# Linear attention over 16 images: the lifted denominators made on ScalarE, with the head, the loads and the tail re-arranged

## The edit

Behind each relu, ScalarE adds the small constant and the scale to the denominators, and VectorE only inverts them; their buffers go from two units to four. The rest: in the head the subtraction for the keys' weights goes to GpSimd, the batch norm's vectors are loaded and rooted later, the first chunk is split in narrower pieces, and the Newton step has three operations; loads of chunks 16 to 23 are issued earlier; for the first image VectorE makes the low part of the query weights; biases are added to fewer chunks at a time; behind the last keys the queries use four banks, the last product uses bank 0, ScalarE and VectorE change their order, and the last output, its addition and its store are halved.

```diff
-            bias_at[slot] = range(due, min(due + 2, slot - 1, NC))
+            bias_at[slot] = range(due, min(due + (2 if slot % NCH in (1, 4) else 1), NC))
...
+    load_at = {2 * (g - FIRST): (g,) for g in range(FIRST, FIRST + NCH)}
+    load_at.update({2 * (g - NCH - 4): (g,) for g in range(FIRST + NCH, XR)})
+    load_at.update({2 * (g - LEAD): (g,) for g in range(XR, NC)})
+    QR = 4
+    SPREAD = 2 * (NC - QLAG)
...
         def ps_q(unit):
-            return ps[:, 4 + unit % 2, :].rearrange("p (n c) -> p n c", n=2)
+            bank = 4 + unit % 2 if unit < SPREAD or unit % QR < 2 else unit % QR
+            return ps[:, bank, :].rearrange("p (n c) -> p n c", n=2)
+        def ps_m(b):
+            return ps_two(7 if b < B - 1 else 0)
+        def ps_last(n):
+            return ps[:, 7 - 7 * n, 0:CH // 2]
...
+        steps = [(0, 0, P), (0, P, CH // 2), (0, CH // 2, CH), (1, 0, CH // 2), (1, CH // 2, CH)]
...
@@ SyncE
+                    for n in range(2):
+                        sp.wait_ge(s_out, H * g + 2 + n)
+                        sp.dma_start(od[b, :, 1, bass.ds(j * CH + n * CH // 2, CH // 2)],
+                                     xs[:, g % XR, 1, n * CH // 2:(n + 1) * CH // 2]).then_inc(s_last, 16)
...
-                if i == 0 and FIRST + s < EARLY:
-                    load(FIRST + s)
-                if i == 0 and EARLY <= s + LEAD < NC:
-                    load(s + LEAD)
+                for g in load_at.get(half, ()):
+                    load(g)
@@ GpSimd
+            pool.wait_ge(s_wthi, 1)
+            pool.wait_ge(s_wk32, 1)
+            nc.gpsimd.tensor_tensor(wkl[:, :, :], wk32[:, :, :], wkh[:, :, :], ALU.subtract).then_inc(s_wtlo, 1)
@@ ScalarE
+            act.wait_ge(s_wt, 1)
+            A.copy(wkh[:, :, :], ps_two(4)).then_inc(s_wthi, 1)
+            A.copy(wk32[:, :, :], ps_two(4)).then_inc(s_wk32, 1)
+            act.wait_ge(s_load[NCH // 2], 16)
             for n, v in enumerate((gamma, beta, bn_mean, bn_var)):
                 act.dma_start(bn[:, n, :], v.rearrange("(h p) -> p h", p=P),
                               allow_slow_non_contiguous=True).then_inc(s_w, 16)
-            act.wait_ge(s_wt, 1)
-            A.copy(wkh[:, :, :], ps_two(4)).then_inc(s_wthi, 1)
-            act.wait_ge(s_bnv, 1)
-            A.activation(bs[:, 1, :], bs[:, 0, :], ACT.Sqrt).then_inc(s_bnsqrt, 1)
             act.wait_ge(s_wt, 2)
+            act.wait_ge(s_wtlo, 1)
             A.copy(wpt[:, :, :], ps_two(5)).then_inc(s_wthi, 1)
...
+            def lift(u):
+                if u == 0:
+                    act.wait_ge(s_consts, 1)
+                act.wait_ge(s_relu, 2 * (u + 1))
+                A.activation(lifted[:, u % QR, :], den[:, u % QR, :], ACT.Identity, bias=deps[:, 0:1],
+                             scale=1.0 / LIFT).then_inc(s_lift, 1)
...
+                    if u > 2 * NC and uq < 2 * NC:
+                        q_relu(uq)
+                        lift(uq)
                     if 0 <= uq - 1 < 2 * NC:
                         q_hi(uq - 1)
...
                     if i == 1 and s == NCH - 3:
+                        act.wait_ge(s_bnv, 1)
+                        A.activation(bs[:, 1, :], bs[:, 0, :], ACT.Sqrt).then_inc(s_bnsqrt, 1)
                         group_std(1)
...
-                    if 0 <= uq < 2 * NC:
+                    if 0 <= uq < 2 * NC and u <= 2 * NC:
                         q_relu(uq)
+                        lift(uq)
@@ VectorE
-            def keys_weights():
-                dve.wait_ge(s_wthi, 1)
-                V.tensor_tensor(wkl[:, :, :], ps_two(4), wkh[:, :, :], ALU.subtract).then_inc(s_wtlo, 1)
...
-                    step(V.tensor_scalar(gneg[:, b % 2, :], gback[:, 0, 0:2 * H:2], -1.0, None, ALU.mult))
                     V.scalar_tensor_tensor(gvar[:, :], gback[:, 0, 1:2 * H:2], GN_EPS, gback[:, 1, 0:2 * H:2],
                                            ALU.add, ALU.add).then_inc(s_gvar, 1)
+                    step(V.tensor_scalar(gneg[:, b % 2, :], gback[:, 0, 0:2 * H:2], -1.0, None, ALU.mult))
...
             def denominators(u):
-                dve.wait_ge(s_relu, 2 * (u + 1))
-                V.tensor_scalar(lifted[:, u % 2, :], den[:, u % 2, :], deps[:, 0:1], 1.0 / LIFT,
-                                ALU.add, ALU.mult).then_inc(s_lift, 1)
                 dve.wait_ge(s_lift, u + 1)
-                V.reciprocal(rden[:, u % 2, :], lifted[:, u % 2, :]).then_inc(s_rden, 1)
+                V.reciprocal(rden[:, u % QR, :], lifted[:, u % QR, :]).then_inc(s_rden, 1)
...
+                if u == 2 * NC - 1:
+                    for n in range(2):
+                        at = slice(n * CH // 2, (n + 1) * CH // 2)
+                        dve.wait_ge(s_o, u + 1 + n)
+                        V.scalar_tensor_tensor(xs[:, g % XR, h, at], ps_last(n), oscale[:, h:h + 1],
+                                               xs[:, g % XR, h, at], ALU.mult, ALU.add).then_inc(s_out, 1)
+                    return
...
+                if b == 0:
+                    for h in range(H):
+                        dve.wait_ge(s_wq32, h + 1)
+                        dve.wait_ge(s_wqhi, h + 1)
+                        V.scalar_tensor_tensor(bx[:, 1, 1, :, h, :], ps_two(6)[:, h, :].rearrange(
+                            "p (i c) -> p i c", i=H), 1.0, bx[:, 1, 0, :, h, :], ALU.mult, ALU.subtract
+                            ).then_inc(s_wqlo, 1)
...
-                    if 0 <= uq < 2 * NC:
+                    if 0 <= uo < 2 * NC and u > 2 * NC:
+                        finish(uo)
+                    if 0 <= uq < 2 * NC and u <= 2 * NC + 1:
                         denominators(uq)
-                    if 0 <= uo < 2 * NC:
+                    if uq + 1 < 2 * NC and u > 2 * NC:
+                        denominators(uq + 1)
+                    if 0 <= uo < 2 * NC and u <= 2 * NC:
                         finish(uo)
@@ TensorE
-                if u >= 2:
+                if u < 2:
+                    pe.wait_ge(s_klo, WIDE - 1 + u)
+                elif u < SPREAD + 2:
                     pe.wait_ge(s_qlo, u - 1)
+                elif u < SPREAD + QR:
+                    pe.wait_ge(s_klo, 2 * NC)
                 else:
-                    pe.wait_ge(s_klo, WIDE - 1 + u)
+                    pe.wait_ge(s_qlo, u - QR + 1)
...
-                else:
+                elif b < B - 1:
                     pe.wait_ge(s_out, 2 * (NCH * (b + 1) + 2 - OLAG))
...
 def newton(V, step, r, v, t1, t2, res):
-    step(V.tensor_tensor(t1, r, r, ALU.mult))
-    step(V.tensor_tensor(t2, t1, v, ALU.mult))
-    step(V.tensor_scalar(t1, t2, -0.5, 1.5, ALU.mult, ALU.add))
-    step(V.tensor_tensor(res, r, t1, ALU.mult))
+    step(V.scalar_tensor_tensor(t1, r, -0.5, v, ALU.mult, ALU.mult))
+    step(V.tensor_tensor(t2, t1, r, ALU.mult))
+    step(V.scalar_tensor_tensor(res, t2, 1.5, r, ALU.add, ALU.mult))
```

More of the change, by code:

```diff
@@ L50, in attention_program @@
     bias_at = {}
-    for slot in range(BIASES, NC + 4):
+    for slot in range(BIASES, NC + OLAG):
         due = sum(len(chunks) for chunks in bias_at.values())
         if slot % NCH not in (0, NCH - 1):
-            bias_at[slot] = range(due, min(due + 2, slot - 1, NC))
+            bias_at[slot] = range(due, min(due + (2 if slot % NCH in (1, 4) else 1), NC))
+        assert sum(len(chunks) for chunks in bias_at.values()) >= min(slot - OLAG + 2, NC)
     assert sum(len(chunks) for chunks in bias_at.values()) == NC
@@ L74, in attention_program @@
     CASTS = 2 * (EARLY - 1)
+    load_at = {2 * (g - FIRST): (g,) for g in range(FIRST, FIRST + NCH)}
+    load_at.update({2 * (g - NCH - 4): (g,) for g in range(FIRST + NCH, XR)})
+    load_at.update({2 * (g - LEAD): (g,) for g in range(XR, NC)})
+    assert sum(len(chunks) for chunks in load_at.values()) == NC - FIRST
     LAST_SUMS = 2 * (NC + QLAG - NCH)
@@ L114, in attention_program @@
         wide = late[:, 14 * C:14 * C + P]
-        den = sb("den", [P, 2, 2])
-        lifted = sb("lifted", [P, 2, 2])
-        rden = sb("rden", [P, 2, 2])
+        wk32 = late[:, 10 * C:12 * C].rearrange("p (h c) -> p h c", h=H)
+        den = sb("den", [P, QR, 2])
+        lifted = sb("lifted", [P, QR, 2])
+        rden = sb("rden", [P, QR, 2])
         bx = sb("bx", [P, 2, 2, H, H, P], F16)
@@ L223, in attention_program @@
         s_wqf = sem("s_wqf")
+        s_wq32 = sem("s_wq32")
+        s_wk32 = sem("s_wk32")
         s_rks = sem("s_rks")
@@ L245, in attention_program, with split_count @@
         SMALL_LOADS = 4
[L249 to L253, removed]
+        steps = [(0, 0, P), (0, P, CH // 2), (0, CH // 2, CH), (1, 0, CH // 2), (1, CH // 2, CH)]
+        def split_count(g, i=1, n=1):
+            if g < 2:
+                return 1 + [step[0::2] for step in steps].index((g, (2 * i + n + 1) * P if g == i == 0 else (i + 1) * CH // 2))
+            return g + 1 + len(steps) - 2
         def weights_behind(b):
-            return NCH * (b + 1) + (2 if b == 0 else 1)
+            return NCH * (b + 1) + 1
```

(96 more changed lines are left out.)

## The computation

```python
xf = gn(x).reshape(B, C, N)                       # B=16, C=256, N=4096
qkv = einsum('oc,bcn->bon', w_qkv, xf).reshape(B, C, 3, N).transpose(0, 3, 1, 2)
q = relu(qkv[..., 0]); k = relu(qkv[..., 1])
v = concatenate([qkv[..., 2], ones((B, N, 1))], axis=-1)
kv = einsum('bnc,bnv->bcv', k, v)
out = einsum('bnc,bcv->bnv', q, kv)
out = (out[..., :-1] / (out[..., -1:] + 1e-5)).transpose(0, 2, 1)
y = einsum('oc,bcn->bon', w_proj, out)
scale = bn_gamma / sqrt(bn_var + 1e-5)
return x + ((y - bn_mean[:, None]) * scale[:, None] + bn_beta[:, None])
```

## Baseline

| what | value |
|---|---|
| time, median of 3 runs (lowest to highest) | 1409.86 us (1408.99 to 1411.83) |
| the profiled execution: its time, its span | 1411.05 us, 1409.2 us |
| TensorE matmuls | 1375.4 us busy, 98% |
| VectorE, ScalarE, GpSimd | 69%, 63%, 36% busy |
| lifted denominators on VectorE (128x2, 256 of them) | 105.1 us busy |
| TensorE busy in 0 to 10, 10 to 20, 20 to 30 us | 1.09, 1.71, 8.61 us |
| TensorE busy in 80 to 100 us; granted clock | 17.77 of 20 us; 0.91 |
| TensorE busy in 100 to 120 and 1320 to 1340 us | 20.00 and 20.00 of 20 us |
| TensorE busy in 1340 to 1360, 1360 to 1400, 1400 to 1409 us | 17.79, 35.82 and 4.96 us |
| ScalarE, an operation of 128x2 (square root at 21.05 us) | 0.20 us |

### One profiled run, no edit

One profiled execution on the slowest core, in us unless ns is written; L12 is line 12 of the kernel. 1 busy time (PEld: TensorE's weight loads), 2 busy tenths in 40 slices (PEclk: granted clock), 3 DMA queues, 4 the chain that ended last, 5 costly groups with the idle time before them and its releaser, 6 DMA issues.

```text
span 1409.2 us, 29655 instructions
## 1 busy us (share of the span) xinstructions
PE 1375.4 (98%) x10965; PEld 1071.9 (76%) x10965; DVE 975.0 (69%) x2239; ACT 887.3 (63%) x2298; POOL 511.2 (36%) x451
## 2 busy tenths in 40 slices
PE   4999999999999999999999999999999999999988
PEld 3877777777777777777777777777777777777754
DVE  7957767676676767767677676767767677664566
ACT  3557675757666565665666656576666666667574
POOL 2743434334343342533333343342433334343100
PEclk9999999999999999999999999999999999999999
DMA  8778988989899998999989899899998989776687
GB/s 279 152 167 180 218 201 199 214 181 232 196 207 211 193 213 194 213 206 195 213 189 226 196 203 203 201 214 200 205 208 194 220 190 219 185 170 150 131 177 197
DMA packets 637728, 279.82 MB, mean 199 GB/s; under 512 B 571024, under 2 KB 572048, under 8 KB 637584
## 3 DMA queue, kind: packets, MB, share of 16 engines
q1 hardware_dynamic: 636496, 277.92, 89.1%
q10 hardware_dynamic: 1088, 0.00, 0.0%
HBM read 68.16 MB, written 67.11 MB: 96 GB/s over the span
## 4 chain that ended last, share of the span: by engine, by line
PE 86%; ACT 1%; DVE 1%; DMA 0%; issue 0%; ACTq 0%; DVEq 0%
PE ps L823 7%; PE ps L824 7%; PE ps L825 7%; PE ps L840 7%; PE ps L842 7%; PE ps L841 7%; PE ps L803 7%; PE ps L805 7%; PE ps L804 7%; PE ps L784 7%; PE ps L785 7%; PE ps L786 7%; PE ps L855 0%; PE ps L857 0%; PE ps L856 0%; ACT ps L439 0%
## 5 line engine op out<-in xcount | busy, mean ns | idle before, releaser
L365 POOL TENSOR_TENSOR xsp<-xn,xsp 128x1024 f16<-128x1024 f32 (+1 forms) x127 | 269.1, 2119 | 662.0 <-ACT xsp L421 623.1
L448 ACT ACTIVATE late<-ps,rden 128x256 f16<-128x256 f32 x512 | 214.5, 470 | 281.3 <-DVE rden L652 280.3
L644 DVE SCALAR_TENSOR_TENSOR klo<-ps,khi 128x512 f16<-128x512 f32 x256 | 176.9, 691 | 210.5 <-ACT khi L427 210.3
L823 PE MATMUL ps<-by,xsp 128*128 128x256 f16 x1024 | 278.8, 272 | 5.8 <-DVE late L658 3.5
L803 PE MATMUL ps<-xt,khi 128*128 128x258 f16 x1024 | 279.5, 273 | 2.4 <-DVE klo L644 1.4
L784 PE MATMUL ps<-wkh,xsp 128*128 128x256 f16 x1024 | 280.2, 274 | 1.4 <-DVE xsp L703 1.4
L805 PE MATMUL ps<-xt,klo 128*128 128x258 f16 x1024 | 280.6, 274 | 0.0
L785 PE MATMUL ps<-wkl,xsp 128*128 128x256 f16 x1024 | 280.3, 274 | 0.0
L786 PE MATMUL ps<-wkh,xsp 128*128 128x256 f16 x1024 | 280.1, 274 | 0.0
L825 PE MATMUL ps<-by,xsp 128*128 128x256 f16 x1024 | 279.3, 273 | 0.0
L824 PE MATMUL ps<-by,xsp 128*128 128x256 f16 x1024 | 279.1, 273 | 0.0
(11 more groups left out here) (112 smaller groups left out, 1846.4 us busy)
## 6 DMA issues: line engine op xcount, KB each, us to landing
xs<-in_x SPq DMA_DIRECT2D x128, 512.0 KB, 4.5
out<-xs SPq DMA_DIRECT2D x127, 512.0 KB, 3.2
xt<-xsp SPq DMA_TRANSPOSE x128, 4.7
late<-late SPq DMA_TRANSPOSE x120, 4.5
late<-in_L_conv_w_qkv SPq DMA_DIRECT2D x3, 256.0 KB, 9.7
out<-xs SPq DMA_DIRECT2D x2, 256.0 KB, 3.0
late<-in_L_conv_w_proj SPq DMA_DIRECT2D x1, 256.0 KB, 10.7
by<-bx SPq DMA_TRANSPOSE x16, 4.7
```

Source lines behind the costliest of these rows:

```text
L823: T.matmul(q_out, x_hi[:, h, at], wq[:, 0, h, :], start=(h == 0), stop=False)
```

## Timing with the edit

Run time stayed within half a per cent, down by 0.21%.

| | before | changed |
|---|---|---|
| median (lowest to highest), 16 runs each | 1411.41 us (1408.99 to 1412.15) | 1407.91 us (1406.15 to 1409.36) |
| ratio, 95% interval | | 0.9979 (0.9972 to 0.9986) |
| span of the profiled execution | 1409.2 us | 1405.8 us |
| busy: TensorE, VectorE, ScalarE | 1375.4, 975.0, 887.3 us | 1374.3, 865.9, 973.4 us |

What follows compares the result with a forecast made beforehand. TensorE, busy 1375.4 of 1409.2 us, was taken as the bound, so only waits could give time: 1.0 + 3.9 + 4.5 + 0.6 = 10.0 us, so 1399.9; with something kept back 1400.6 us, range 1397.8 to 1404.5.

Steps and rivals of the forecast that it cites:

- I take 4.5 of 6.4 us: Tail: four query banks, a bank for the last product and the new order were to save 4.5 of 6.4 us.
- the price of the lift: Lifted denominators: about 0.2 us of ScalarE, 63% busy, in each of 256 units; no gain expected in the middle.
- The three waits named: Tail: queries wait 3.5 us for two banks, the last product 1.5 for an output, the outputs 1.4 for VectorE.
- The halved last output and store, 0.6 us: End of the tail: halving the last output and its store was to give some 0.6 us.
- Around 82 us, 3.9 us: Queries' 2.23 us wait gone through earlier loads and VectorE's query weights, plus about 1.8 us of clock: 3.9 us together.
- The reading: Around 82 us: last keys' remainder comes behind VectorE's delayed statistics; queries start 0.05 us after its end, having waited 2.23.
- The head, 1.0 us: Before the first keys at 24.57 us: projection matmuls end just 1.39 us earlier; 1.0 us taken, as ScalarE may load a table.
- I expect nothing from them in the middle: Middle: the lifted denominators cost ScalarE about 0.2 us a unit and relieve VectorE, but were to gain nothing.
- The way it would end slower: Full middle: a quarter of ScalarE's 256 x 0.2 us delays keys or query banks, 13 us more: 1414 us; chance 0.04.

## Review

### Why the prediction was wrong

The kernel got faster, as forecast, but by some 3 us and not by 9.3. **Main cause:** in the tail, where no keys are left, the change gives ScalarE more work than it has room for. It makes there the lift of every unit (the constant and the scale of its denominators), and biases that were all added by slot 130 now reach slot 137. ScalarE is busy 19.7 of the 20 us from 1360 to 1380 us, 13.6 before, and the tail behind the last keys takes 78.4 us instead of 75.0 (77.5 in a second execution). With the biases dealt out as before it took 73.6 us and the kernel 1403.42 us; with the lift back on VectorE the tail took 74.1 us; with both undone 71.9 us. TensorE is busy 18.3 of those 20 us in the changed kernel (17.8 before), and 20.0, 19.9 and 20.0 in these three.

- **The step that failed: "I take 4.5 of 6.4 us" in the tail,** and with it the price of the lift: about 0.2 us a unit, on an engine 63% busy, taken for nothing. The three waits named were addressed, and two of them went. But new ones came, 8.0 us of TensorE's waits in the tail in place of 6.4, and the tail grew by 3.4 us. The lift took 0.295 us, not the 0.2 of the square root that it was read from. The share of 63% did not mislead by itself, as ScalarE was 68% busy in these 20 us of the kernel before; what was not added up there is the new work, eight lifts (2.4 us) and the biases of four chunks (5.2 us). TensorE makes a unit in 2.6 us (its queries of two units start at 1378.24 and 1380.84 us). That the biases were only dealt differently was listed among the changes and priced at nothing.
- **The rest of that step was too large as well.** With lift and biases undone, four banks, the bank of the last product, the new order and the halved output are all still there, and the tail is 3.1 us shorter than before, where 4.5 + 0.6 us had been forecast; 3.0 us of waits are left in it. How these 3.1 us split among the four is not shown.
- **The halved last output and store, 0.6 us:** they are inside that tail and were not measured by themselves. The end hangs on SyncE's queue: in all three runs that kept the biases of the last two chunks out from between the last two high parts, 17.3 to 17.4 us lie between the last turning of queries but one and the end, against 18.2 in the kernel before. With those biases there, it is 17.8 to 19.4 us; moved behind the last high part by themselves, they gave back 1.2 to 2.0 us of it, though TensorE's wait fell by 2.4 us, from 3.6 to 1.2, and its slow matmuls went as well.
- **Around 82 us, 3.9 us:** right in size. In the pair of traces the queries start 2.2 us earlier, 0.1 to 0.2 of it from the head, and the granted clock of 80 to 100 us rose from 0.91 to 1.00, about 1.8 us. With the loads alone back in their old slots the wait was 2.48 us, the clock 0.91, and the kernel took 1412.02 us; from the queries' start to the last keys it took 1248.8 us there and 1247.1 in the changed kernel, so the fall of the clock cost 1.7 us. The reading was only half right: besides the keys' low part, the turned query weights came just as late, and with the old loads they alone ended the wait. What VectorE's making of the first query weights gives by itself was not measured.
- **The head, 1.0 us:** 0.2 us in this pair. The keys did start 1.76 us earlier, more than forecast. The sums behind them wait 2.27 us for the first turned chunk, whose turning is issued only 0.65 us earlier (25.30 against 25.95 us), and start at 30.58 us against 30.74. That wait is new, and it can cost more than the head gives: in four of the seven traces with the new head the granted clock of 30 to 40 us was 0.83, and from the first sums to the last matmul ahead of the queries these took 50.9 to 51.3 us, where the changed kernel's first trace, at 1.00, and the kernel before took 49.3 and 49.2. The second execution of the changed kernel is one of the four: its queries start at 81.39 us, 1.1 and not 2.2 us earlier than before.
- **"I expect nothing from them in the middle":** too little. The middle was taken to be without a gap, from two stretches of 20 us. Between 125 and 155 us of the kernel before, VectorE was busy 23.0 of 30 us and the sums waited 2.4 us for it; in the changed kernel they wait for nothing. With the lift back on VectorE 1.2 us of this returned, with lift and biases back 2.2 us, and with the biases alone back nothing. So the lift's move is what gave it. The Trainium skill, "Perfetto Trace Analysis", section "Optimizing Scalar/DVE Operations", says that moving work to ScalarE may make sense where VectorE is saturated. The traces agree as far as the gain goes (2.4 us to none), already at 77% busy; and the tail, where ScalarE with the lifts and the late biases is busy 19.7 of 20 us, shows the same move where the receiver is the full one.
- **The way it would end slower,** ScalarE's lift delaying the full middle, did not occur: TensorE is busy 20.00 of 20 us from 100 to 120 and from 1320 to 1340 us. ScalarE's lift hurt, but in the tail.

The ledger of the two spans: 0.2 (head), 2.0 (wait at 82 us), 1.8 (clock), 2.4 (sums) are 6.4 of the 6.8 us won by the last keys; 3.4 lost in the tail; 3.4 left. It is the ledger of one pair: in the second execution of the changed kernel 5.7 us are won, 2.5 lost and 3.2 left. The loss in the tail as a whole is shown by the runs. How it splits between lift and biases is not: they share ScalarE, and each alone gives back more than half. That the time at half clock lengthens the end rests on three executions with the same wait of 3.6 us: at a granted clock of 0.66, 0.83 and 1.00 the end took 19.4, 18.6 and 18.1 us.

### What to carry to other kernels

Add up the new work of the engine that receives it stage by stage, the head and the tail by themselves, over all edits that give it some: ScalarE, 63% busy over the span and 68% in the tail, was 99% busy there with the lifts and the late biases. In a tail, list in program order what each engine does between the last two pieces on the path: work that may be done any time, like a bias, belongs ahead of it or behind it. And follow the last stores back along the queue that issues them before paying for a wait of TensorE there.

### What the runs showed of the hardware

- The clock's fall behind a wait is not the same in every execution. After the wait of 3.6 us in the tail the granted clock of 1390 to 1400 us was 0.66 in one execution of the changed kernel and 0.83 in another (1.2 GHz for part of it); with the loads in their old slots it stayed at 1.00 to 1406 us. In the head, all seven traces with the new head show a wait of 2.2 to 2.3 us for the first turned chunk; from 30 to 40 us four of them show a granted clock of 0.83 and three 1.00.
- A turning's time to land went with what was issued just ahead: the query weights landed 5.2 to 5.3 us after their issue behind another turning (six traces) and 7.2 us after it when a load had been issued 0.8 us before (one trace). That the load is the reason was not tested.
- On 128x2, ScalarE's square root took 0.20 us and the lift, which applies a scale and a bias of one value per partition, 0.295 us.
